# Vision transformer block: fp32 transposes of normalised tokens, high and low split out of their PSUM bank

## The chip, the cores and the metric

The kernel runs on one core of a Trainium2 chip. The metric is the device time of one execution in microseconds. A core has TensorE (matrix products; PE in the profile, with its weight loads as PEld), VectorE (DVE), ScalarE (ACT), GpSimd (POOL) and SyncE (SP), which here only issues DMAs. Each engine works through its own queue in order, and the queues meet in semaphores.

## The reference

A patch embedding, one attention layer and one feed-forward layer, for 128 images of 16 patches and one class token each, width E = 192, 12 heads of 16, hidden width 768:

```
w   = einsum('po,eco->ecp', pinv, proj_weight)      # 1024 -> 256 pixels per patch
h   = einsum('bcipjq,ecpq->bije', x, w) + proj_bias # (128, 16, 192)
h   = concat([cls_tok, h], axis=1)                  # (128, 17, 192)
qkv = layernorm(h) @ w_qkv + b_qkv
h   = h + (softmax(q k^T / 4) v) @ w_out + b_out
h   = h + gelu(layernorm(h) @ in_weight^T + in_bias) @ out_weight
```

All of it is in float32. The kernel computes the products after a layer norm in float32r, with operands split into a high part (the value rounded to float32r) and a low part (what is left): x w is taken as xh wh + xh wl + xl wh.

## The kernel before

The 128 images form G = 8 groups of 16 images, so 256 patch tokens (TILES = 2 tiles of 128) in each. Class tokens have the same embedding in all images; their part of the projections is done once, in 32 columns beside group 0, and they are carried to the end in a tile of their own (hbcls, cTc, h2c).

The order of every engine's work is written out by hand. After the folding of pinv into the weights (fold, eight steps) and a first stretch for groups 0 to 2 comes a loop over i = 0 to 7. Iteration i holds the attention of group i in two half steps s0 and s1 of eight images (scores, softmax_top, exp, p_transposes, p_out, pv, softmax_sum, context, c_transposes, c_out), the query, key and value projections of group p = i + 1 (project_group, qk_out, masks, values), the embedding of group a = i + 2 (embed_group, embedded, norm_stats_1, norm_1), the output projection, second layer norm and first feed-forward product of group d = i - 1 (out_proj, ffn1, gelu, low_gelu), and the second feed-forward product of group i - 2 (second_ffn, finished). In iterations 2 to 5 all of this takes part; iteration 1, 6 and 7 are exceptions in each engine's list. The last group's second layer norm is cut in two: one tile early (early_ffn), the other with the class tokens at the end.

The step of the change is the way from a normalised tile to its transposed high and low parts, once for the first layer norm (xn1, xs1, xT1) and once for the second (xn2, xs2, xT2):

1. VectorE: normalise writes xn (L827 to L832).
2. ScalarE: high copies xn to the float32r high part in xs (L658), one instruction of 384 columns for two tiles; high_1 (L714).
3. VectorE: low subtracts it from xn, the low part in xs (L834); low_1 (L918).
4. TensorE: turn (L289) transposes the 384 columns [high | low] of a tile in three 128x128 float32r pieces, the middle one of which holds 64 columns of each; turn_group (L430). The first tile's results go to one PSUM bank, the second tile's to another (turn_bank).
5. ScalarE: turn_out (L654) copies each bank to xT, one instruction of 384 columns per tile; turned_1 (L705).
6. TensorE: split_product (L263) takes five products per output. xT has three chunks of 128 rows: high 0 to 127; high 128 to 191 with low 0 to 63; low 64 to 191. The weights are laid out to match, as the host repeats them twice in a row (chunks, L1118): wqkv_hi and win_hi in three chunks, the low parts in two.

GpSimd takes the inverse root of the variance (rstd), adds the output bias to h_s (hb_s, 384 columns), and in iteration 0 subtracts the low parts of w2 (L1097, six instructions) and of win (L1103, eight of 192 columns). VectorE's masks (L866) write the keys six times, each through a head mask, into kbd; scores need them. SyncE carries the values over DRAM into vbd in twelve small DMAs per group (place_v, L218), which pv waits for. ScalarE's queue also issues the loads of groups 3 and 4 (load_x, L699).

## Time and profile before

| | |
|---|---|
| median of 3 runs | 224.06 us (223.97 to 224.38) |
| the profiled execution | 223.67 us |
| its span in the profile | 221.9 us |
| mean granted TensorE clock | 0.992 of full speed |
| HBM read, written | 14.56 MB, 3.27 MB |
| TensorE busy | 95% of the span |
| VectorE, ScalarE, GpSimd busy | 68%, 53%, 16% |

The span is what the profiler records from the first to the last instruction. Busy is the share of the span in which an engine has an instruction under way; matmuls are pipelined, so a matmul's own duration (250 to 350 ns) is longer than the distance to the next one, and what a matmul costs is that distance. A release in brackets at the end of a row says how long the engine stood idle ahead of it and whose instruction ended the wait.

### The profile page before, as it was taken

What the parts mean: (1) busy time and instruction counts of PE and PEld (TensorE: products, weight loads), DVE (VectorE), ACT (ScalarE), POOL (GpSimd) and SP (SyncE); (2) the same over time, 40 slices, a digit from 0 to 9 for tenths busy, and PEclk for the clock granted to TensorE, in tenths of its full rate; (3) what the DMA queues carried; (4) which work ended last, traced back from release to release, by engine and by line L of the source; (5) the groups of instructions that cost most, each with busy time, mean ns of one, the idle gap of its engine ahead of it and who ended that gap; (6) DMA issues with size and microseconds to landing.
All of it is one profiled execution on the core that took longest, in us unless ns stands there. A gap on an engine that the chain in (4) does not pass through costs nothing. (4 is left out here: it accounts for less than half of the span.)

```text
span 221.9 us, 5736 instructions
## 1 busy us (share of the span) xinstructions
PE 210.2 (95%) x2301; PEld 191.2 (86%) x2301; DVE 150.0 (68%) x379; ACT 118.0 (53%) x252; POOL 35.4 (16%) x46
## 2 busy tenths in 40 slices
PE   7999999888989999999999999999999998899994
PEld 3776999776889799999999999999999887789894
DVE  1004576766899686968696869687968777757634
ACT  2000404584347941894179517951795498276770
POOL 9002032329312001200130013001300100101000
PEclk9999999996999999999999999999999999999999
DMA  6979984226341130531220122002200031010001
GB/s 177 360 164 362 391 308 160 49 27 182 32 149 36 16 57 3 182 30 44 50 26 0 38 47 29 3 34 50 27 3 23 15 56 18 0 38 3 3 35 53
DMA packets 35226, 18.20 MB, mean 82 GB/s; under 512 B 27776, under 2 KB 32768, under 8 KB 35072
## 3 DMA queue, kind: packets, MB, share of 16 engines
q1 hardware_dynamic: 34144, 15.46, 26.9%
q10 hardware_dynamic: 1056, 2.38, 3.0%
q8 instruction: 18, 0.29, 0.6%
q14 instruction: 8, 0.07, 0.1%
HBM read 14.56 MB, written 3.27 MB: 80 GB/s over the span
## 5 line engine op out<-in xcount | busy, mean ns | idle before, releaser
L1076 POOL TENSOR_TENSOR rstd<-ve,mhalf 128x2 f32<-128x2 f32 (+1 forms) x18 | 12.6, 702 | 164.8 <-DVE ve L824 164.8
L659 ACT ACTIVATE xs<-xn 128x384 fp32r<-128x384 f32 (+1 forms) x18 | 9.1, 505 | 42.7 <-DVE xn L830 42.7
L261 PE MATMUL d<-wf,x_s 128*128 128x192 f32 x168 | 30.6, 333 | 0.6 <-DVE wf L893 0.6
L928 DVE TENSOR_TENSOR gl_lo<-pinv_s,gl_hi 128x512 fp32r<-128x512 f32 (+1 forms) x26 | 17.7, 682 | 17.6 <-ACT gl_hi L675 17.6
L261 PEld LDWEIGHTS d<-wf,x_s 128*128 128x128 f32 x168 | 27.2, 192 | 2.1 <-issue 1.1
L261 PE MATMUL d<-xT,win_hi 128*128 128x256 f32 x138 | 26.2, 286 | 0.0
L871 DVE TENSOR_SCALAR kbd<-kT,mask_s 96x544 f32<-96x544 f32 x48 | 22.1, 527 | 0.0
L261 PE MATMUL d<-w_s,gl_hi 128*128 128x384 f32 x90 | 21.5, 354 | 0.1
L261 PEld LDWEIGHTS d<-xT,win_hi 128*128 128x128 f32 x138 | 20.1, 188 | 1.3 <-ACT xT L655 0.3
L261 PE MATMUL d<-xT,wqkv_hi 128*96 128x256 f32 (+1 forms) x90 | 19.3, 294 | 1.0 <-ACT xT L655 1.0
L671 ACT ACTIVATE pinv_s<-d,bin_s 128x256 f32<-128x256 f32 x46 | 19.1, 465 | 1.1 <-PE d L261 1.0
L261 PE MATMUL d<-xT,win_lo 128*128 128x256 f32 x92 | 18.3, 280 | 0.0
L616 ACT ACTIVATE pexp<-ssub 128x408 f32<-128x408 f32 x16 | 8.7, 544 | 15.4 <-DVE ssub L845 15.3
L675 ACT ACTIVATE gl_hi<-pinv_s 128x512 fp32r<-128x512 f32 (+1 forms) x26 | 16.2, 624 | 0.8
L261 PEld LDWEIGHTS d<-w_s,gl_hi 128*128 128x128 f32 x90 | 15.2, 189 | 1.4 <-ACT gl_hi L675 0.4
L620 ACT ACTIVATE pT<-a_ps 102x512 f32<-102x512 f32 x15 | 9.0, 597 | 12.7 <-PE a_ps L334 12.7
L261 PE MATMUL a_ps<-vbd,pT 102*32 102x96 f32 x480 | 13.0, 249 | 2.7 <-issue 1.7
L261 PE MATMUL s_ps<-kbd,qT 96*32 96x102 f32 x512 | 15.1, 255 | 0.0
L261 PEld LDWEIGHTS a_ps<-vbd,pT 102*32 102x32 f32 x480 | 9.8, 109 | 5.7 <-issue 3.2
L261 PEld LDWEIGHTS d<-xT,win_lo 128*128 128x128 f32 x92 | 14.1, 188 | 0.0
L261 PEld LDWEIGHTS d<-xT,wqkv_hi 128*96 128x96 f32 x90 | 12.7, 162 | 1.1 <-ACT xT L655 1.1
L261 PEld LDWEIGHTS s_ps<-kbd,qT 96*32 96x32 f32 x512 | 12.1, 109 | 1.7 <-issue 1.7
(138 smaller groups left out, 435.8 us busy)
## 6 DMA issues: line engine op xcount, KB each, us to landing
x_s<-xt SPq DMA_DIRECT2D x6, 768.0 KB, 7.9
wt_s<-wt SPq DMA_DIRECT2D x8, 288.0 KB, 4.8
x_s<-xt ACTq DMA_DIRECT2D x2, 768.0 KB, 6.5
v_dram<-wt_s SPq DMA_DIRECT2D x8, 192.0 KB, 2.1
vbd<-v_dram SPq DMA_DIRECT2D x96, 16.0 KB, 2.0
out_p<-wt_s SPq DMA_DIRECT2D x8, 192.0 KB, 1.9
wt_s<-win SPq DMA_DIRECT2D x1, 1152.0 KB, 8.2
pinv_s<-pinvt SPq DMA_DIRECT2D x8, 128.0 KB, 5.2
```

Source lines behind the costliest of these rows:

```text
L261: return pe.matmul(out, lhsT, rhs, start=start, stop=stop)
L616: act.activation(pexp[:], ssub[:], ACT.Exp, scale=SCALE).then_inc(act_exp, 1)
L620: act.activation(pT[:, s % 2].rearrange("p a b q -> p (a b q)"), attn_bank(s)[0:HK, :], ACT.Copy).then_inc(act_pt, 1)
L659: return act.activation(xs[:, at:at + n, 0, :], xn[:, at:at + n, :], ACT.Copy)
L671: last = act.activation(raw[:, m * w:(m + 1) * w], src[:, m * w:(m + 1) * w], ACT.Gelu, bias=bin_s[:, c:c + 1])
L675: act.activation(gl[0][:, chunks[0]:chunks[0] + k, cols], raw[:, 0:k * w].rearrange("p (c n) -> p c n", c=k), ACT.Copy).then_inc(act_gh, 1)
L871: ins = dve.tensor_scalar(kbd[:, :, :, h * NT:(h + 1) * NT].rearrange("p a b t -> p (a b) t"), kT[:].rearrange("p a (b t) -> p (a b) t", t ...
L928: dve.tensor_tensor(gl[1][:, at, cols], gl_raw[:, n % 2, 0:k * w].rearrange("p (c n) -> p c n", c=k), gl[0][:, at, cols].bitcast(F32), ALU ...
L1076: pool.tensor_tensor(rstd[:, ln, at:at + n], ve[:, ln, at:at + n], mhalf[:, 0:n], ALU.pow).then_inc(pool_rstd, 1)
```

## The change

- The transposes (turn) take xn itself, in fp32: two per tile, columns 0 to 127 and 128 to 191. Both tiles go into one bank, which turned() reads as two chunks of up to 256 columns.
- ScalarE's high reads this bank and writes the high parts into xT: one instruction of 128 partitions and 256 columns and one of 64 partitions. VectorE's low then subtracts the high part from the same bank into xT, again two instructions. xs1, xs2, id_r and the copies and subtractions on them are gone.
- xT has other chunks: high 0 to 127; high 128 to 191 with low 128 to 191; low 0 to 127. The weights lie in wqkv_s and win_s, four chunks each (two high, two low), and the number of products stays five. wqkv and win come in three DMAs each, of two chunks' bytes instead of three. GpSimd's subtraction for win is four instructions of two chunks by 192.
- Products now wait for VectorE's low (dve_lo, dve_lo2) where they waited for ScalarE's copy; transposes wait for normalise (dve_xn, dve_xn2) where they waited for low, and for the bank to be read by low.
- The order changes: group 1's transposes stand between two projections of group 0, embed_group(3, 0) before scores of iteration 0 and embed_group(3, 1) after the second scores of iteration 0 (before: 3, 0 there and 3, 1 at the start of iteration 1); in iteration 0 exp(s0) comes before qk_out(p, 1) on ScalarE; load_x(4) comes after qk_out(0, 0); low_1 comes after the first softmax_top of an iteration and low_2 before the second softmax_sum.

```diff
-        def turn_bank(p, t):
-            return v_ps[t] if p >= 3 else d_ps[t + (2 if p == 2 else 0)]
+        def turn_bank(p):
+            return v_ps[1] if p >= 2 else d_ps[0]
 
         def embed_bank(a, t):
-            return v_ps[t] if a == 2 else d_ps[t + (2 if a == 1 else 0)]
+            return v_ps[t] if a == 2 or (a, t) == (3, 0) else d_ps[t + (2 if a == 1 else 0)]
+
...
-            sp.dma_start(win_raw, win).then_inc(win_in, 16)
+            sp.dma_start(win_raw[:, 0], win[:, 0]).then_inc(win_in, 16)
+            sp.dma_start(win_raw[0:EB, 1], win[0:EB, 1]).then_inc(win_in, 16)
+            sp.dma_start(win_raw[EB:P, 1], win[EB:P, 2]).then_inc(win_in, 16)
...
-            def split_product(out, hi, lo, cols, xT, n):
-
-                mm(out, hi[:, 0, cols], xT[:, 0, 0:n], True, False)
-                mm(out, lo[:, 0, cols], xT[:, 0, 0:n], False, False)
-                mm(out, lo[:, 1, cols], xT[:, 1, 0:n], False, False)
-                mm(out, hi[:, 1, cols], xT[:, 1, 0:n], False, False)
-                return mm(out, hi[:, 2, cols], xT[:, 2, 0:n], False, True)
+            def split_product(out, w, cols, xT):
+
+                mm(out, w[:, 0, cols], xT[:, 0], True, False)
+                mm(out, w[:, 2, cols], xT[:, 0], False, False)
+                mm(out, w[:, 1, cols], xT[:, 1], False, False)
+                mm(out, w[:, 3, cols], xT[:, 1], False, False)
+                return mm(out, w[:, 0, cols], xT[:, 2], False, True)
...
-            def turn(bank, xs, t):
-
-                src = xs[:, t].rearrange("p a e -> p (a e)")
-                for c in range(3):
-                    last = pe.transpose(bank[:, c * P:(c + 1) * P].bitcast(F32R), src[:, c * P:(c + 1) * P], id_r[:, :])
-                return last
+            def turn(bank, xn, t, at):
+
+                cols = slice(at * P, (at + 1) * P)
+                pe.transpose(turned(bank, 2 * P)[:, 0, cols], xn[:, t, 0:P], id_s[:, :])
+                return pe.transpose(turned(bank, 2 * P)[0:EB, 1, cols], xn[:, t, P:E], id_s[:, :])
...
+                pe.wait_ge(dve_lo, p + 1)
+                if f == 2 and v_early(p):
+                    pe.wait_ge(act_ct, 2)
+                    pe.wait_ge(dve_val, p)
...
-                pe.wait_ge(dve_lo, p + 1)
+                pe.wait_ge(dve_xn, p + 1)
                 if p == 0:
                     pe.wait_ge(dve_h, TILES)
                 if p == 1:
-                    pe.wait_ge(dve_val, 1)
+                    pe.wait_ge(dve_lo, p)
                 if p == 2:
-                    pe.wait_ge(act_qk, 2 * p)
+                    pe.wait_ge(dve_h, TILES * 3)
                 if p >= 3:
-                    pe.wait_ge(act_x2, p - 2)
-                turn(turn_bank(p, 0), xs1, 0)
-                turn(turn_bank(p, 1), xs1, 1).then_inc(pe_t1, 1)
+                    pe.wait_ge(dve_lo2, p - 2)
+                turn(turn_bank(p), xn1, 0, 0)
+                turn(turn_bank(p), xn1, 1, 1).then_inc(pe_t1, 1)
+
+            def turn_second(d):
+                pe.wait_ge(dve_xn2, d + 1)
+                pe.wait_ge(dve_lo, min(d + 3, G))
+                turn(v_ps[1], xn2, 0, 0)
+                turn(v_ps[1], xn2, 1, 1).then_inc(pe_t2, 1)
 
             def second_ffn(e, t):
...
-            for f in (1, 2, 0):
-                project_group(0, f)
+            project_group(0, 1)
+            project_group(0, 2)
+            turn_group(1)
+            project_group(0, 0)
+            embed_group(3, 0)
 
             for i in range(G):
                 prj, emb = i + 1 < G, i + 2 < G
                 p, a, d = i + 1, i + 2, i - 1
                 s0, s1 = STEPS * i, STEPS * i + 1
-                if i == 0:
-                    turn_group(p)
-                    project_group(p, 1)
-                if i == 1:
-                    embed_group(a, 1)
                 scores(s0)
                 if i == 0:
+                    project_group(p, 1)
                     project_group(p, 2)
                     project_group(p, 0)
                     p_transposes(s0)
                     scores(s1)
-                    embed_group(a + 1, 0)
+                    embed_group(a + 1, 1)
                     pv(s0)
                     p_transposes(s1)
                     c_transposes(s0)
@@ -495,7 +511,7 @@
                 pe.wait_ge(act_ct, STEPS * (d + 1))
                 pe.wait_ge(act_g, 3 * d)
                 if i == 1:
-                    pe.wait_ge(dve_h, TILES * a + 1)
+                    pe.wait_ge(dve_val, 2)
                 out_proj(d_ps[0], cT[:, d % 2], 0)
...
-                pe.wait_ge(act_x2, d + 1)
+                pe.wait_ge(dve_lo2, d + 1)
...
-            pe.wait_ge(act_x2, G)
+            pe.wait_ge(dve_lo2, G)
...
-            def turn_out(bank, xT, t):
-                return act.activation(xT[:, :, t * P:(t + 1) * P],
-                                      bank[:, 0:3 * P].rearrange("p (c t) -> p c t", c=3), ACT.Copy)
-
-            def high(xs, xn, n, at=0):
-                return act.activation(xs[:, at:at + n, 0, :], xn[:, at:at + n, :], ACT.Copy)
+            def high(xT, bank, cols):
+                src = turned(bank, cols.stop - cols.start)
+                act.activation(xT[:, 0, cols], src[:, 0], ACT.Copy)
+                return act.activation(xT[0:EB, 1, cols], src[0:EB, 1], ACT.Copy)
 
...
-            def turned_1(p):
+
+            def high_1(p):
                 act.wait_ge(pe_t1, p + 1)
                 if p >= 1:
                     act.wait_ge(pe_qk, 2 * p)
                     act.wait_ge(pe_v, p + 1)
-                for t in range(TILES):
-                    last = turn_out(turn_bank(p, t), xT1, t)
-                last.then_inc(act_x1, 1)
-
-            def high_1(a):
-                act.wait_ge(dve_xn, a + 1)
-                if a >= 1:
-                    act.wait_ge(pe_t1, a)
-                high(xs1, xn1, TILES).then_inc(act_hi1, 1)
+                high(xT1, turn_bank(p), slice(0, GT)).then_inc(act_x1, 1)
+
+            def high_2(d):
+                act.wait_ge(pe_t2, d + 1)
+                if d >= 1:
+                    act.wait_ge(pe_f1, 3 * d)
+                high(xT2, v_ps[1], slice(0, GT)).then_inc(act_x2, 1)
 
             high_1(0)
+            qk_out(0, 1)
+            high_1(1)
+            qk_out(0, 0)
             load_x(4)
-            turned_1(0)
-            high_1(1)
-            qk_out(0, 1)
...
+                    exp(s0)
                     qk_out(p, 1)
-                exp(s0)
...
+                if prj:
+                    high_1(p)
+                exp(s0)
                 p_out(s0)
-                if i == 1:
...
-                if not emb:
+                if not emb or i == 1:
                     c_out(s0)
-                if i == 1:
-                    c_out(s0)
-                act.wait_ge(pe_t2, d + 1)
-                if d >= 1:
-                    act.wait_ge(pe_f1, 3 * d)
-                turn_out(v_ps[0], xT2, 0)
-                turn_out(v_ps[1], xT2, 1).then_inc(act_x2, 1)
+                high_2(d)
...
-            def low(xs, xn, n, at=0):
-
-                return dve.tensor_tensor(xs[:, at:at + n, 1, :], xn[:, at:at + n, :],
-                                         xs[:, at:at + n, 0, :].bitcast(F32), ALU.subtract)
+            def low(xT, bank, cols):
+
+                src = turned(bank, cols.stop - cols.start)
+                dve.tensor_tensor(xT[:, 2, cols], src[:, 0], xT[:, 0, cols].bitcast(F32), ALU.subtract)
+                return dve.tensor_tensor(xT[EB:P, 1, cols], src[0:EB, 1], xT[0:EB, 1, cols].bitcast(F32), ALU.subtract)
...
-            def low_1(a):
-                dve.wait_ge(dve_xn, a + 1)
-                dve.wait_ge(act_hi1, a + 1)
-                low(xs1, xn1, TILES).then_inc(dve_lo, 1)
+            def low_1(p):
+                dve.wait_ge(act_x1, p + 1)
+                low(xT1, turn_bank(p), slice(0, GT)).then_inc(dve_lo, 1)
+
+            def low_2(d):
+                dve.wait_ge(act_x2, d + 1)
+                low(xT2, v_ps[1], slice(0, GT)).then_inc(dve_lo2, 1)
 
             def low_hidden(n, chunks, cols):
...
             norm_stats_1(0)
+            dve.wait_ge(act_cls_x, 1)
+            low(xT1, d_ps[3], slice(GT, GT + CW)).then_inc(dve_cls_lo, 1)
             norm_1(0)
             dve.wait_ge(pe_v, 1)
             dve.tensor_tensor(vcls[:], s_ps[0:CW, 0:E], spread[0:CW, 3, :], ALU.add).then_inc(dve_cls_val, 1)
-            low_1(0)
             for t in range(TILES):
                 embedded(1, t)
             norm_stats_1(1)
+            low_1(0)
             norm_1(1)
-            embedded(2, 0)
-            low_1(1)
-            embedded(2, 1)
+            for t in range(TILES):
+                embedded(2, t)
             values(0)
             masks(0)
+            low_1(1)
             norm_stats_1(2)
...
                     values(p)
+                if i == 1:
+                    values(p)
+                low_2(d)
                 summed = softmax_sum(s1)
                 if emb:
                     norm_1(a)
-                if i == 1:
-                    values(p)
                 if prj:
...
+            dve.wait_ge(act_x2, G)
+            low(xT2, d_ps[0], slice(GT, GT + P)).then_inc(dve_lo2, 1)
...
-                    for c in range(2):
-                        for n in range(4):
-                            at = slice(n * E, (n + 1) * E)
-                            ins = pool.tensor_tensor(win_lo[:, c, at], win_raw[:, c, at], win_hi[:, c, at].bitcast(F32),
-                                                     ALU.subtract)
+                    for n in range(4):
+                        at = slice(n * E, (n + 1) * E)
+                        ins = pool.tensor_tensor(win_s[:, 2:4, at], win_raw[:, :, at], win_s[:, 0:2, at].bitcast(F32),
+                                                 ALU.subtract)
                     ins.then_inc(pool_w, 1)
```

## Rows read from the trace of the kernel before

**Rows 1.** The page, part 1: busy us, share of the span, instructions

```profile
PE 210.2 (95%) x2301; PEld 191.2 (86%) x2301; DVE 150.0 (68%) x379; ACT 118.0 (53%) x252; POOL 35.4 (16%) x46
```

**Rows 2.** Windows: us, then busy us of PE, PEld, DVE, ACT, POOL, clock, DMA

```profile
80.00:100.00 20.00, 20.00 (x258) 18.78 (x257) 15.64 (x41) 11.87 (x27) 2.36 (x3) 1.00 0.30 71
```

**Rows 3.** Timeline of one iteration: start us, us, engine, line, operation, tiles, count

```profile
108.52 2.22 PE L261 MATMUL d<-wf,x_s 128*128 128x192 f32 x12
...
110.44 0.76 PE L293 MATMUL v<-id_r,xs 128*128 128x128 f32 x6
...
111.04 0.61 PE L357 MATMUL a_ps<-id_s,wt_s 128*96 128x128 f32 x4
```

**Rows 4.** Instruction groups by form: busy us, mean ns of one | idle before

```profile
L655 ACT ACTIVATE xT<-v 128x384 fp32r<-128x384 f32 x24 | 10.4, 487 | 3.2 <-PE v L293 3.2
...
L836 DVE TENSOR_TENSOR xs<-xn,xs 128x384 fp32r<-128x384 f32 x16 | 9.0, 560 | 1.5 <-ACT xs L659 1.5
...
L659 ACT ACTIVATE xs<-xn 128x384 fp32r<-128x384 f32 x16 | 8.4, 524 | 25.8 <-DVE xn L830 25.8
...
L629 ACT ACTIVATE cT<-a_ps 96x256 f32<-96x256 f32 x15 | 5.5, 368 | 0.4 <-PE a_ps L357 0.4
...
L906 DVE TENSOR_TENSOR h_s<-d,spread 128x192 f32<-128x192 f32 x14 | 4.8, 354 | 4.7 <-PE d L261 3.9 <-DVE xn L830 0.8
...
L880 DVE TENSOR_TENSOR wt_s<-v,spread 128x384 f32<-128x384 f32 x4 | 2.2, 557 | 0.0
```

**Rows 5.** Timeline of the start, up to the scores of iteration 1

```profile
34.28 1.00 POOL L1092 TENSOR_TENSOR hb_s<-h_s,spread 128x384 f32<-128x384 f32 x1
...
34.42 1.26 DVE L830 TENSOR_SCALAR xn<-h_s,mv,rstd 128x192 f32<-128x192 f32 x2 [0.89 <-POOL rstd L1076]
...
38.46 2.55 DVE L871 TENSOR_SCALAR kbd<-kT,mask_s 96x544 f32<-96x544 f32 x6
...
50.73 0.87 PE L261 MATMUL a_ps<-vbd,pT 102*32 102x96 f32 x32 [1.72 <-issue]
...
51.78 5.66 POOL L1103 TENSOR_TENSOR win_lo<-wt_s,win_hi 128x192 fp32r<-128x192 f32 x8
...
52.13 4.30 DVE L871 TENSOR_SCALAR kbd<-kT,mask_s 96x544 f32<-96x544 f32 x6
...
57.14 0.94 PE L261 MATMUL s_ps<-kbd,qT 96*32 96x102 f32 x32
...
58.38 0.64 PE L357 MATMUL v<-id_s,wt_s 128*96 128x128 f32 x4 [0.29 <-DVE wt_s L861]
```

**Rows 6.** Windows in the gap at 49 us and behind it

```profile
48.90:50.70 1.80, 0.11 (x1) 0.00 (x0) 0.36 (x1) 1.80 (x2) 1.80 (x5) 1.00 0.98 71
...
52.00:54.00 2.00, 2.00 (x26) 1.35 (x28) 2.00 (x4) 1.05 (x3) 2.00 (x4) 0.50 0.98 390
```

**Rows 7.** Timeline at the start of iteration 2

```profile
75.15 0.70 PE L293 MATMUL v<-id_r,xs 128*128 128x128 f32 x6 [0.41 <-DVE xs L836]
...
76.74 0.19 PEld L261 LDWEIGHTS d<-w_s,gl_hi 128*128 128x128 f32 x1 [0.44 <-ACT gl_hi L675]
```

**Rows 8.** Timeline of iterations 6 and 7

```profile
178.04 0.19 PEld L261 LDWEIGHTS d<-xT,win_hi 128*128 128x128 f32 x1 [0.30 <-ACT xT L655]
...
193.19 0.54 ACT L616 ACTIVATE pexp<-ssub 128x408 f32<-128x408 f32 x1 [1.17 <-DVE ssub L845]
...
193.67 0.70 PE L293 MATMUL v<-id_r,xs 128*128 128x128 f32 x6 [0.93 <-DVE xs L836]
...
195.52 0.36 DVE L1029 TENSOR_TENSOR h<-d,hb_s 128x192 f32<-128x192 f32 x1 [0.24 <-PE d L261]
...
196.75 0.56 DVE L861 TENSOR_TENSOR wt_s<-a_ps,rinv 128x384 f32<-128x384 f32 x1
...
197.89 0.60 PE L357 MATMUL a_ps<-id_s,wt_s 128*96 128x128 f32 x4
```

**Rows 9.** Timeline of the tail

```profile
210.07 0.38 PE L261 MATMUL a_ps<-xT,win_hi 128*128 128x256 f32 x1 [0.25 <-ACT xT L655]
```

166 lines of the change are left out of this document (66 added, 100 removed).

## The prediction

> **What bounds the kernel now.** I read the page's busy times first, then windows, then the timeline of one iteration, then the timeline of both ends. TensorE is busy 210.2 of 221.9 us [rows 1]. In the windows from 80 to 160 us it is busy 20.00 of every 20 us (one of four such windows is shown), VectorE 15.64, ScalarE 11.87, at granted clock 1.00 [rows 2]. So from iteration 2 to iteration 6 only work taken off TensorE moves the end; VectorE and ScalarE count there only where they become late. At both ends TensorE stands still in places: 1.72 us ahead of the first attention-times-values product at 50.73 [rows 5], 0.41 us ahead of the token transposes of iteration 2 and 0.44 at 76.74 [rows 7], 0.30 at 178.04 and 0.93 at 193.67 [rows 8], 0.25 in the tail [rows 9]. There the order of the queues decides. The profiled execution took 223.67 us, its span and 1.8 us around it. I add on that base. The median of the runs shown is 224.06, 0.39 more, and goes on at the end.
>
> **Part 1, TensorE.** Per two tiles six fp32r transposes become four fp32 ones. The six start at 110.44 and what follows at 111.04 [rows 3]: 0.60 at most, and by the row's own 0.76 with 0.26 of pipeline at least 0.50; I take 0.52. The new form, fp32 over 128 moving columns, stands in the trace with 96 stationary columns: four span 0.61 with the last one's pipeline of about 0.28 in it, so 0.11 apart, 0.44 for four. Saved: 0.08 per group. The side on which I know nothing is a 128-column fp32 weight load. Above: fp32 matmuls with such loads are (2.22 - 0.33)/11 = 0.17 apart [rows 3], and if every other transpose cost that, a group would take 0.56 and lose 0.04. Below: at the 0.087 of the fp32r form (0.52/6) a group would save 0.17. I take 0.11, the row of the same operation. On the saturated stretch lie ten groups, -0.8 (ends +0.4 and -1.8). The products keep their number and widths.
>
> **Part 2, ScalarE.** Removed per group: two copies xT of 487 ns, 0.38 apart, and one copy xs of 524 [rows 4], about 1.4 us. Added: two copies out of PSUM, 256 wide; the 96x256 one took 368 [rows 4], the pair about 0.65 (ends: 0.5 overlapped, 0.74 end to end). ScalarE gets 0.75 us lighter per group. Where it sets a start, that helps: the second FFN product of iteration 2 waited for gl_hi at 76.74 [rows 7].
>
> **Part 3, VectorE.** Removed: one xs subtraction of 560. Added: two subtractions 256 wide with one input in PSUM. From 354 for 192 columns and 557 for 384 out of PSUM [rows 4], 256 columns are 0.42, and the pair, overlapped by 0.1, is 0.75 (ends 0.7 and 0.84): 0.2 to 0.3 more per group. In the steady middle 0.4 to 0.5 per iteration more on 15.64 of 20 is hidden by TensorE. But the place changes too. The subtraction stood in front of the transposes, now it stands behind ScalarE's copy. VectorE's queue is in order: while low_2 waits for the transpose and for high_2, softmax_sum, norm_1, masks and the context of the second half step wait behind it, and TensorE's c_transposes wait for that context. In iterations 2 to 5 the layer norm's statistics stand before low_2 and cover the wait.
>
> **Part 4, the start.** Both halves of the third embedding are pulled ahead (about 2 us of matmuls each, as the 2.22 in [rows 3]), into the idle times before 50.73. TensorE then has nothing to do from the end of the second half step's values product (I reckon 53.6: 50.73, 0.9, the transposes, ScalarE's copy and again 0.9) until scores of iteration 1, which need the masks. VectorE builds these from 52.13, in 4.30 us instead of the 2.55 of the undisturbed set at 38.46, because GpSimd works on win_lo beside it [rows 5]. Scores ran at 57.14, when the masks were just done: the embedding that filled the wait before is gone, and the wait isn't. GpSimd's part changes from eight 192-wide subtractions (5.66/8 = 0.71 apart) to four 384-wide ones. A mask got through once per GpSimd instruction: six masks in 4.30 is 0.72 each. And a normalise of two took 1.26 behind a 384-wide GpSimd instruction of 1.00 [rows 5], so the wait is for the whole instruction. Half of that 1.00 is a 192-wide one alone, 0.50, and the pair costs 0.22 above it; with 384-wide ones a mask goes every 1.2 us. GpSimd also starts later, since ScalarE reaches the w2 copy later, so about three masks fall beside small and two beside large instructions: 52.0 + 3 x 0.75 + 2 x 1.2 + 0.4 gives 57.0 (ends: 55.9 if a mask gets in anywhere, 58.7). That is 57.14 again. Context and c_transposes follow at 58.4 as before. So 4 us of work pulled ahead bring nothing there.
>
> Beside it stands the clock. After the gap at 49 us (TensorE busy 0.11 of 1.80) the granted clock was 0.50 from 52 to 54 [rows 6], the 1.2 GHz level of 1.2 and 2.4. The new gap is over 3 us, and I expect the low level behind it, in scores, c_transposes and out_proj. The 0.94 us of scores, the 0.64 of c_transposes [rows 5] and out_proj would take up to twice their time. Bounds for the stage: -0.9 (no low clock, and the one before gone) and +1.4; I take +0.8. low_1 of the next group, now ahead of the residual add, is in it with 0.3.
>
> At the start of iteration 2 the transposes no longer wait for VectorE's xs (0.41), nor the FFN product for gl_hi (0.44 on the weight load, of which I count 0.3, since that load runs ahead of its product) [rows 7]: -0.75 with one group's transposes.
>
> DMAs: three for wqkv and three for win instead of one each, two fewer chunks to carry, four more issues on SyncE, ahead of load_x(1), load_x(2) and the class token's store. They are hidden behind the folding and ahead of a store that waits for VectorE. ScalarE's load_x(4) moves behind qk_out(0, 0) and is not needed before iteration 2. I count nothing; if the cover went, it would be the 1.72 us at 50.73 again, in full.
>
> **Part 5, iteration 6.** ffn1 started at 178.04, 0.30 after it could, on ScalarE's xT [rows 8]. Now ScalarE's pair of 0.65 replaces the two copies, but 0.75 of low_2 follow: 178.3. +0.25.
>
> **Part 6, iteration 7.** On the old clock: exp of the last half step ends at 193.73, c_out takes 0.37, high_2 runs to 194.75, low_2 to 195.5. Behind low_2 wait softmax_sum and finished, which ran from 193.73 to the residual add at 195.52, 1.55 without its wait of 0.24. The add is at 197.05, the context 1.23 later (196.75 - 195.52), at 198.3, and c_transposes go from 197.89 to 198.9 [rows 8]. The transposes gain 0.93 by not waiting for xs, but the context isn't made any earlier by it. +1.0.
>
> **Part 7, tail.** early_ffn now needs the subtraction behind low_gelu, +0.3. In the last ffn1 the wait of 0.25 for xT [rows 9] is followed by a 0.75 pair, against one xs stage less; about even.
>
> Sum: -0.8 + 0.8 - 0.75 + 0.25 + 1.0 + 0.3 = +0.8, and +0.15 for semaphores of the added stage that I can't place: 223.67 + 0.95 + 0.39 = 225.0 us.
>
> **A rule weighed.** GpSimd and VectorE, by the rows: a mask and a 192-wide instruction together take 0.72, less than the 0.42 (2.55/6) and 0.50 one after the other [rows 5]. The Trainium skill, SBUF — State Buffer, section "SBUF: two separate sides", says that the shared ports are an exclusive lock held for the whole instruction and the loser fully blocks. By that rule a mask with a 384-wide one costs 1.42 instead of 1.2, the masks end about 0.4 later, and the sum would be 225.4. The trace agrees on who waits, by the 1.26, and not on the full length of the pair.
>
> **Rivals.** (B) The other side: masks don't pay for the longer GpSimd instructions. They end before 56.0, scores start with them, the gap is a microsecond shorter and the clock stays at 1.00. Then the start gives -0.95 in place of +0.8. From masks ending before about 56.4 this decides, since everything after is chained to it. For it: less GpSimd time in all, fewer bytes. Against: the 1.26 of the normalise. 225.0 - 1.75 = 223.2 us. (C) The waits of parts 5 to 7 are covered, because high_2 comes earlier than I think or VectorE's pair overlaps: 225.0 - 1.3 = 223.7, no measurable change. Against it: the order in the code puts softmax_sum behind low_2. (D) All gets its bad end: low clock in two stretches running, masks to 58.7, the 128-column fp32 load at 0.17: +0.6, +0.5, +0.8, giving 226.9. That the change doesn't do what it says can't be: the transposes' type and number are in the code.
>
> **Chances.** A (as summed, 224.5 to 225.8) 0.45, B 0.24, C 0.18, D 0.13. A measurement tells 0.2%, 0.45 us, from no change. Faster takes B and a little of C: 0.24. Same takes most of C and A's lower edge: 0.2. Slower: 0.56. The range holds A and C and most of B and D: 222.9 to 226.7.
>
> **What would show it.** Right: fp32 transposes 0.11 apart; masks of iteration 1 that end near 57 beside four GpSimd instructions of 1.2 us; a TensorE gap of over 3 us ahead of scores, and a low clock behind it; softmax_sum in iteration 7 that starts after low_2, and c_transposes there a microsecond later relative to scores of iteration 7; windows of 20.00 in the middle as before. Wrong: scores of iteration 1 before 56.4, or c_transposes of iteration 7 without an idle time before them.

## The result and the profile after

The changed kernel took 227.97 us (median of 4 runs, 226.84 to 229.40) beside 224.01 of the kernel before: ratio 1.0189, 95% interval 1.0118 to 1.0261. Run once more, unchanged, it took 228.32, ratio 1.0136 (1.0075 to 1.0197). (A ratio is formed over all executions and is not the quotient of the two medians.) It is slower by some 3 to 4 us; the forecast was 225.0 with a range up to 226.7.

The page of the profiled execution (228.41 us, span 226.6), part 1, to be read against [rows 1]:

```profile
PE 209.9 (93%) x2267; PEld 191.2 (84%) x2267; DVE 152.3 (67%) x397; ACT 105.0 (46%) x235; POOL 34.5 (15%) x42
```

TensorE's busy time is the same as before to 0.3 us, and the span is 4.7 longer. So the loss is idle time, and slow matmuls hide any gain in the busy time. Where it lies is read from the starts of the same work in both timelines. Half step s is the first (even s) or second half of iteration s/2; "values product" is attention times values.

| From, to | before | after | change |
|---|---|---|---|
| start, embedding of group 0 | 22.28 | 22.95 | +0.67 |
| to scores of half step 0 | 19.87 | 21.47 | +1.60 |
| to its values product | 8.58 | 8.27 | -0.31 |
| to scores of half step 2 (iteration 1) | 6.41 | 7.74 | +1.33 |
| to scores of half step 4 (iteration 2) | 16.66 | 18.56 | +1.90 |
| to scores of half step 12 | 90.28 | 89.22 | -1.06 |
| to scores of half step 15 (iteration 7) | 25.27 | 24.87 | -0.40 |
| to the last ffn1 | 20.72 | 21.72 | +1.00 |
| to the end | 11.80 | 11.80 | 0.00 |
| span | 221.87 | 226.60 | +4.73 |

Five microseconds are lost before iteration 2, of which I had forecast 0.8; the iterations up to scores(15) then give back 1.5, and the rest costs 1.0.

The first two rows belong together. In the kernel after, scores(0) start 18.07 behind the start of ScalarE's copy of wqkv (26.35 to 44.42), and by 18.07 to 18.09 in the traces of runs 1, 2, 4, 7, 8 and 9 too, whenever the embedding began. So the whole +2.27 up to scores(0) comes by way of that copy.

**The first loss**, ScalarE's timeline at the class token, after:

```profile
25.05 1.28 ACT L694 ACT_TABLE_LOAD   x1 [25.05 <-DMA wqkv_raw<-wqkv]
26.35 1.16 ACT L694 ACTIVATE wqkv_s<-wqkv_raw 128x1152 fp32r<-128x1152 f32 x1
```

And before:

```profile
2.14 1.28 ACT L686 ACT_TABLE_LOAD   x1 [2.14 <-issue]
5.36 0.31 ACT L686 ACTIVATE id_r<-id_s 128x128 fp32r<-128x128 f32 x1 [1.94 <-DMA bqkv_s<-bqkv]
...
23.44 1.64 ACT L690 ACTIVATE wqkv_hi<-wqkv_raw 128x1728 fp32r<-128x1728 f32 x1 [0.53 <-DMA wqkv_raw<-wqkv]
```

ScalarE's function table is loaded at its first activation. Before, that was the small copy of the identity, id_r, which the change removes because nothing needs it any more; the load lay at 2.14, in idle time. After, the first activation is the copy of wqkv, and the load begins only when wqkv has landed. Besides, wqkv lands 1.6 us later. SyncE's queue shows how that can be:

```profile
10.99 0.43 SPq L213 DMA_DIRECT2D wqkv_raw<-wqkv  x1
11.47 3.90 SPq L214 DMA_DIRECT2D wqkv_raw<-wqkv  x1
15.41 1.56 SPq L215 DMA_DIRECT2D wqkv_raw<-wqkv  x1
17.01 1.21 SPq L205 DMA_DIRECT2D x_s<-xt  x2
```

An issue takes 0.43 at first, and then one takes 3.90 (second column: us); I read that as a queue that is full, which is argued and not shown. Before, all of wqkv was issued at 10.92 and the long issue, 3.50, was that of x(1), which nobody missed. After, it is that of the second of wqkv's three pieces. TensorE then waits 1.77 for the class token's columns at 31.05.

**The second and third loss**, VectorE, GpSimd and TensorE ahead of iteration 1, after, to be read against [rows 5]:

```profile
54.09 6.28 DVE L852 TENSOR_SCALAR kbd<-kT,mask_s 96x544 f32<-96x544 f32 x6
```
```profile
51.91 3.56 POOL L1076 TENSOR_TENSOR w_s<-wqkv_raw,w_s 128x192 fp32r<-128x192 f32 x6 [4.64 <-ACT w_s L736]
55.43 4.64 POOL L1081 TENSOR_TENSOR win_s<-wt_s,win_s 128x384 fp32r<-128x384 f32 x4
```
```profile
54.82 0.87 PE L264 MATMUL v<-vbd,pT 102*32 102x96 f32 x32
60.43 1.61 PE L264 MATMUL s_ps<-kbd,qT 96*32 96x102 f32 x32 [4.74 <-DVE kbd L852]
61.97 1.09 PE L361 MATMUL v<-id_s,wt_s 128*96 128x128 f32 x4
```

The masks start 1.96 later and take 6.28 instead of 4.30. TensorE has nothing to do for 4.74 us, and the work behind the gap is slow: 1.61 for scores that took 0.94, 1.09 for c_transposes that took 0.64. The windows give the clock (busy us of PE, PEld, DVE, ACT, POOL, then granted clock):

```profile
60.00:62.00 2.00, 1.57 (x33) 1.28 (x33) 1.72 (x4) 0.00 (x0) 0.07 (x1) 0.53 0.35 32
62.00:64.00 2.00, 2.00 (x12) 1.78 (x10) 1.17 (x2) 0.50 (x3) 0.00 (x0) 0.50 0.73 88
64.00:66.00 2.00, 2.00 (x7) 2.00 (x7) 1.20 (x3) 1.03 (x3) 0.00 (x0) 0.50 0.75 310
66.00:68.00 2.00, 2.00 (x14) 1.88 (x14) 1.31 (x5) 0.60 (x1) 0.00 (x0) 0.77 0.03 12
```

The clock is at 0.50, the 1.2 GHz level, for 6.8 us, from about 60 to 67. Before it was there for 3.4 us, from about 52 [rows 6], in work that the masks held up anyway.

**The gain**, one group's transposes in the steady part:

```profile
115.49 0.27 PE L295 MATMUL v<-id_s,xn 128*128 128x128 f32 x1
115.60 0.27 PE L296 MATMUL v<-id_s,xn 128*64 128x128 f32 x1
115.70 0.27 PE L295 MATMUL v<-id_s,xn 128*128 128x128 f32 x1
115.81 0.27 PE L296 MATMUL v<-id_s,xn 128*64 128x128 f32 x1
115.92 0.60 PE L361 MATMUL a_ps<-id_s,wt_s 128*96 128x128 f32 x4
```

Four in 0.43, from 115.49 to 115.92; the six before took 0.60 from start to next start [rows 3].

**Iteration 7**, VectorE and TensorE, against [rows 8]:

```profile
198.19 0.42 DVE L817 TENSOR_TENSOR xT<-v,xT 128x256 fp32r<-128x256 f32 x1 [1.48 <-ACT xT L666]
198.63 0.42 DVE L818 TENSOR_TENSOR xT<-v,xT 64x256 fp32r<-64x256 f32 x1
199.08 0.58 DVE L832 TENSOR_REDUCE ssum<-pexp 128x24 f32<-128x408 f32 x1
```
```profile
200.75 1.40 PE L264 MATMUL d<-xT,win_s 128*128 128x256 f32 x10 [0.80 <-DVE wt_s L919]
202.23 0.64 PE L361 MATMUL a_ps<-id_s,wt_s 128*96 128x128 f32 x4
```

softmax_sum (L832) stands behind low_2 (L817, L818), and so does finished(5, 1), for whose L919 TensorE's ffn1 waits 0.80.

### The profile page after: what moved, and what is told of

It is laid out like the page before. It is cut to its first block, busy times and chain, and to the rows that moved or that the text cites. A ratio compares the mean times of both kernels' runs of the same rounds, so it can differ in the third digit from the quotient of the medians.

```text
span 226.6 us, 5666 instructions
## 1 busy us (share of the span) xinstructions
PE 209.9 (93%) x2267; PEld 191.2 (84%) x2267; DVE 152.3 (67%) x397; ACT 105.0 (46%) x235; POOL 34.5 (15%) x42
## 4 chain that ended last, share of the span: by engine, by line
PE 64%; DVE 14%; ACT 7%; SPq 6%; DMA 4%; issue 3%; POOL 1%; ACTq 0%; DVEq 0%
PE d L264 40%; PE v L264 7%; PE s_ps L264 5%; PE a_ps L264 5%; DMA wqkv_raw<-wqkv 4%; DVE kbd L852 3%; ACT pinv_s L678 2%; PE a_ps L361 2%; PE a_ps L338 2%; SPq L214 2%; SPq L208 2%; SPq L209 2%; DVE st L800 1%; PE v L295 1%; ACT gl_hi L682 1%
## 5 line engine op out<-in xcount | busy, mean ns | idle before, releaser
L264 PE MATMUL d<-xT,win_s 128*128 128x256 f32 x230 | 29.5, 283 | 1.3 <-DVE wt_s L919 0.8
L264 PEld LDWEIGHTS d<-xT,win_s 128*128 128x128 f32 x230 | 27.6, 188 | 2.6 <-issue 1.0
L911 DVE TENSOR_TENSOR gl_lo<-pinv_s,gl_hi 128x512 fp32r<-128x512 f32 (+1 forms) x26 | 17.6, 681 | 17.7 <-ACT gl_hi L682 17.7
L264 PE MATMUL d<-wf,x_s 128*128 128x192 f32 x156 | 28.0, 331 | 0.6 <-DVE wf L874 0.6
L264 PEld LDWEIGHTS d<-wf,x_s 128*128 128x128 f32 x156 | 25.1, 190 | 1.8 <-DVE wf L874 1.0
L852 DVE TENSOR_SCALAR kbd<-kT,mask_s 96x544 f32<-96x544 f32 x48 | 24.1, 570 | 0.0
L264 PE MATMUL d<-xT,wqkv_s 128*96 128x256 f32 (+1 forms) x150 | 21.5, 289 | 0.0
L264 PE MATMUL s_ps<-kbd,qT 96*32 96x102 f32 x512 | 15.7, 263 | 5.0 <-DVE kbd L852 4.7
L264 PEld LDWEIGHTS d<-xT,wqkv_s 128*96 128x96 f32 x150 | 18.2, 162 | 0.3 <-issue 0.2
L264 PEld LDWEIGHTS s_ps<-kbd,qT 96*32 96x32 f32 x512 | 12.6, 112 | 6.8 <-DVE kbd L852 5.0
L694 ACT ACT_TABLE_LOAD x1 | 1.3, 1283 | 25.1 <-DMA wqkv_raw<-wqkv 25.1
L264 PE MATMUL d<-wout_s,cT 96*128 96x192 f32 x60 | 12.4, 353 | 0.0
```

The lines of the kernel that those rows point to most:

```text
L264: return pe.matmul(out, lhsT, rhs, start=start, stop=stop)
L852: ins = dve.tensor_scalar(kbd[:, :, :, h * NT:(h + 1) * NT].rearrange("p a b t -> p (a b) t"), kT[:].rearrange("p a (b t) -> p (a b) t", t ...
L911: dve.tensor_tensor(gl[1][:, at, cols], gl_raw[:, n % 2, 0:k * w].rearrange("p (c n) -> p c n", c=k), gl[0][:, at, cols].bitcast(F32), ALU ...
```

## The experiments

Theory: the start is lost in four places that one can repair one by one: the table load, the three DMAs, the longer GpSimd instructions beside the masks, and the empty TensorE with the low clock behind it; iteration 7 is lost to the order of VectorE's queue. Rivals: the start is hidden by other chains, so that a repair uncovers the next wait; or the clock decides and not the waits. Each edit is on the kernel after, unless said. All times are medians, and the numbers of a trace are those of one profiled execution. Of the repairs in runs 1 to 9 only that of run 7 lies clear of both measurements of the kernel after; runs 1 to 3 lie below the first (1.0118 to 1.0261) and overlap the second (1.0075 to 1.0197), and runs 4, 8 and 9 overlap both, so that what those show is read from their traces.

**1. The table load early.**

```
 act.wait_ge(small_in, 16 * 3)
+act.activation(warm_s[:], id_s[:], ACT.Copy)
 act.wait_ge(wqkv_in, 16 * 3)
```

> The kernel after, with one small ScalarE Copy (128x128 out of the identity) placed ahead of the wait on the wqkv transfers. Theory (the table load stands behind the first activation's wait): in the kernel after, the profile has ScalarE's table load at 25.05, 1.28 us long, and the wqkv copy at 26.35; here the load falls before 20 us, the copy starts within 0.1 of the wqkv landing, and everything of the start up to scores(0) comes about 1.3 us earlier (44.42 to 43.1). Of this I expect about 1.0 us at the end (masks(1) and the gap before scores(2) still stand): 227.0 beside 228.0 for the kernel after. Rival (the start is hidden behind SyncE's and VectorE's chains anyway): the table load moves but scores(0) stays at 44.4 within 0.3, and the end too.

Measured: 226.34 us, ratio to the kernel before 1.0071 (1.0035 to 1.0108). ScalarE's timeline:

```profile
2.13 1.28 ACT L694 ACT_TABLE_LOAD   x1 [2.13 <-issue]
5.41 0.31 ACT L694 ACTIVATE warm_s<-id_s 128x128 fp32r<-128x128 f32 x1 [1.99 <-DMA bqkv_s<-bqkv]
24.65 1.16 ACT L696 ACTIVATE wqkv_s<-wqkv_raw 128x1152 fp32r<-128x1152 f32 x1 [18.93 <-DMA wqkv_raw<-wqkv]
```

The copy starts the moment wqkv lands, where it started 1.30 behind that, and scores(0) follow 18.09 later, at 42.74 instead of 44.42. Of these 1.68, 1.3 are the table load; the other 0.4 are wqkv's landing at 24.65, which with three DMAs lies between 24.25 and 25.05 over the traces. The table load was on the path. The rival that the start is hidden falls. The clock was again low for 6.8 us.

**2. One DMA each for wqkv and win**, laid out in two chunks in memory.

```
-sp.dma_start(wqkv_raw[:, 0], wqkv[:, 0]).then_inc(wqkv_in, 16)
-sp.dma_start(wqkv_raw[0:EB, 1], wqkv[0:EB, 1]).then_inc(wqkv_in, 16)
-sp.dma_start(wqkv_raw[EB:P, 1], wqkv[EB:P, 2]).then_inc(wqkv_in, 16)
+sp.dma_start(wqkv_raw[:], wqkv).then_inc(wqkv_in, 16)
```

> The kernel after, with wqkv and win laid out in two chunks, so that each comes in one DMA instead of three. Theory (three DMAs hold up SyncE's queue and land late): wqkv lands at about 23.4 as in the kernel before instead of 25.05, the table load then begins there, and the start comes 1.6 us earlier (wqkv copy 26.35 to 24.7, scores(0) 44.42 to 42.8); the embedding of group 0 also begins 0.3 to 0.7 earlier (22.95 to about 22.4). End: 1.3 to 1.6 us less than the kernel after, about 226.5. Rival (the two chunks share the DMA engines with x, so the number of DMAs does not matter): wqkv lands at 25 still and nothing moves.

Measured: 225.81 us, ratio 1.0045 (1.0006 to 1.0085). wqkv is there 2 us earlier, and the table load with it:

```profile
23.04 1.28 ACT L690 ACT_TABLE_LOAD   x1 [23.04 <-DMA wqkv_raw<-wqkv]
24.34 1.16 ACT L690 ACTIVATE wqkv_s<-wqkv_raw 128x1152 fp32r<-128x1152 f32 x1
```

scores(0) come at 42.42, 2.00 earlier and again 18.08 behind the start of the copy. With one DMA wqkv is there at 23.14 at the latest in six traces, with three at 24.25 at the earliest in eight, so the rival falls. The edit changes the number of the DMAs and the layout in memory at once; which of the two counts is not separated. The clock was low for 3.4 us in this trace, not 6.8.

**3. Both, and nothing else.**

> The kernel after, with the two repairs of the start together and nothing else: one DMA for wqkv and one for win, and a small ScalarE Copy ahead of the wqkv wait. Theory (table load 1.3 and landing 1.6 are two losses that add): the wqkv copy starts at 23.1, scores(0) near 41.6 (44.42 in the kernel after, 42.4 with one DMA alone, 42.7 with the Copy alone); masks(1) and the gap ahead of scores(2) stay, with a stretch at clock 0.5; the end near 225.0. Rival (one covers the other): scores(0) at 42.4, the end 225.8 as with one DMA alone.

Measured: 225.62 us, ratio 1.0081 (1.0052 to 1.0110). The wqkv copy starts at 22.63, before the embedding of group 0 (23.16) does; from the embedding to scores(0) it is 19.56, and 19.54 to 19.56 in the four later traces that hold both repairs (runs 11 to 14). The copy alone would have allowed scores(0) at 22.63 + 18.08 = 40.71, and they came at 42.72: once wqkv is early enough, the embeddings themselves are the path. Measured from the embedding, the two losses together are 21.47 - 19.56 = 1.9, less than the 1.3 of the table load and the 2.0 of run 2, as only what sticks out behind the embedding's path counts. Neither text had it right. The time missed the theory's 225.0 by 0.6; the stretch at low clock was again 6.8 us.

**4. GpSimd's win subtraction in eight narrow instructions.**

```
-for n in range(4):
-    ... pool.tensor_tensor(win_s[:, 2:4, at], win_raw[:, :, at], ...)
+for c in range(2):
+    for n in range(4):
+        ... pool.tensor_tensor(win_s[:, 2 + c, at], win_raw[:, c, at], ...)
```

> The kernel after, with GpSimd's subtraction for the low part of win in eight instructions of 128x192 instead of four of 128x2x192. Theory (a masks instruction of VectorE and GpSimd's instruction beside it hold each other up, and the longer GpSimd one costs more): masks(1), 6.28 us in the kernel after, falls to about 4.3 as before; the idle of TensorE ahead of scores(2), 4.74 us, falls to about 2.7, the stretch at clock 0.5 behind it from 6.8 to 3.4 us, and the end comes 2.0 us earlier by the gap and up to 1.2 more by the clock: about 225. Rival (the number of elements decides, not the size of one instruction): masks(1) stays near 6.3 and the end near 228.

Measured: 227.10 us, ratio 1.0121 (1.0078 to 1.0164).

```profile
54.00 4.68 DVE L852 TENSOR_SCALAR kbd<-kT,mask_s 96x544 f32<-96x544 f32 x6
```

The masks are 1.60 shorter than in the first trace of the kernel after and 0.94 shorter than in its second (5.62, run 6), where three of them fell beside wide instructions and not four. One beside a narrow instruction goes every 0.75, one beside a wide one every 1.15. So the width of a GpSimd instruction counts. The gap of TensorE is 3.13 (4.74 and 4.08 in the kernel after). In the trace scores(4) come 2.6 earlier, of which 0.9 is a low stretch of 3.4 instead of 6.8; the median is only 0.9 lower, and by the ratios it is not told apart from the kernel after. The length of the low stretch differs between executions of one kernel, and a median mixes its cases.

**5. The same the other way round: the kernel before, with the four wide instructions.**

> The kernel before, with that one step alone: four GpSimd instructions of 128x2x192 for the low part of win instead of eight of 128x192. Theory: masks(1) rises from 4.30 to about 6.3 us, the gap ahead of scores(2) grows by 2 us, the stretch at clock 0.5 doubles from 3.4 to 6.8 us, and the end comes about 2.5 to 3 later: 226.7 beside 224.0. Rival (the masks are not hurt, as in my rival B): 224.0 within 0.4. If the gap grows but the clock stretch does not, the end comes 2 later and no more.

Measured: 226.27 us beside 224.14, ratio 1.0074 (1.0030 to 1.0119), so about 1.7 to 2.1 later; in the traces the end is 0.8 later.

```profile
52.51 4.86 DVE L871 TENSOR_SCALAR kbd<-kT,mask_s 96x544 f32<-96x544 f32 x6
```

My 6.3 was wrong: only three masks instructions fell beside wide ones, and TensorE's embedding still lay over the wait, so that scores(2) came 0.28 later. The width costs 0.9 to 1.6 us of masks in the new order and 0.6 in the old. That the median lost more than the trace goes with the clock: none of the ten executions had a mean granted clock above 0.992, and 14 of the 31 of the kernel before in the same measurement had 0.997 or more.

**6. The kernel after, once more.**

> The kernel after, unchanged, to see how far its start and its clock repeat: seven variants of it so far had stretches at clock 0.5 ahead of the first 68 us of 6.8, 3.4 or 0 us. Theory (the length of the stretch belongs to this schedule): again 6.8 us behind the gap ahead of scores(2), scores(4) near 79.0, median 227 to 228. Rival (it differs from run to run of one kernel): another length, and scores(4) 0.8 to 1.7 earlier with it; the spread of the times over 10 runs would then be that of the stretch, 225.5 to 229.

Measured: 228.32 us (226.95 to 228.69). The low stretch of 6.8 us ahead of 68 us is back, and there was another one that no trace had so far, at 32 to 36 us:

```profile
30.00:34.00 4.00, 2.97 (x15) 2.97 (x16) 2.66 (x10) 0.00 (x0) 1.66 (x2) 0.75 0.89 302
34.00:38.00 4.00, 4.00 (x23) 3.98 (x22) 1.50 (x6) 0.21 (x1) 1.15 (x2) 0.83 0.25 101
```

It lies behind the wait for the class token's columns (2.15 us here) and costs 1.7: scores(0) start 19.75 behind the start of the copy of wqkv (26.32 to 46.07), not 18.07. Both texts have a part: the 6.8 repeats, and the clock elsewhere differs between executions of one kernel.

**7. GpSimd's win subtraction only after the masks.**

```
 pool.wait_ge(act_w, 3)
+pool.wait_ge(dve_k, 2)
```

> The kernel after, with one more wait on GpSimd: its subtraction for the low part of win begins only once masks(1) are through. Theory (the four 128x2x192 instructions beside the masks hurt them): four of the six masks instructions fall from 1.15 us each towards 0.42 to 0.75, masks(1) from 6.28 to about 3.5, the gap ahead of scores(2) from 4.74 to about 2.5; the win part is ready 5 us later, by about 64, before ffn1 asks for it at 69: end about 225 beside 228. With the eight narrower instructions masks(1) were 4.7 and the end 227.1, so I now give the clock half: if the stretch at 0.5 stays 6.8 us, 226. Rival (the masks are slow beside any GpSimd instruction and scores(2) waits for something else next): scores(2) gains under 1 us and the end stays at 227.5.

Measured: 224.48 us, ratio 1.0027 (0.9992 to 1.0063), the largest gain of one edit.

```profile
53.54 3.41 DVE L852 TENSOR_SCALAR kbd<-kT,mask_s 96x544 f32<-96x544 f32 x6
```
```profile
57.10 3.87 POOL L1082 TENSOR_TENSOR win_s<-wt_s,win_s 128x384 fp32r<-128x384 f32 x4 [1.68 <-DVE kbd L852]
```
```profile
56.00:60.00 4.00, 2.32 (x42) 1.86 (x43) 3.37 (x8) 0.84 (x4) 2.90 (x4) 1.00 0.30 27
60.00:64.00 4.00, 3.62 (x59) 3.38 (x61) 3.51 (x12) 2.10 (x5) 1.67 (x3) 1.00 0.51 89
```

The gap is 1.88, and in this trace no stretch at low clock follows: scores(2) to scores(4) take 16.85. They take 17.7 with a low stretch of 3.4 (runs 2 and 4) and 18.6 with one of 6.8 that begins at most 0.7 ahead of scores(2) (the kernel after, runs 3 and 9). Where 1.8 or 2.6 of the 6.8 lay in the idle time ahead of scores(2), they take 18.11 (run 6) and 17.76 (run 1). So a stretch at 0.50 costs about a quarter of that part of it that lies in the work behind scores(2): 0.85 for 3.4 us, 1.7 where nearly all of 6.8 does. scores(4) stand at 73.85, the kernel before has them at 73.80. The profiled execution was the fastest of ten, though: eight of them had a mean granted clock of 0.992 or less, as executions with a low stretch have, so that the median of 224.48, 0.5 under the theory's 225, is not the price of a kernel without one.

**8. The embedding back behind the values product.** embed(3, 1), the second tile's embedding of the fourth group, behind pv(1) on TensorE, and its copy-out behind context(1) on VectorE.

> The kernel after, with one move undone: in iteration 0 embed(3,1), 2.2 us of TensorE, stands again behind pv(1) as in the kernel before and not ahead of pv(0), and its copy-out stands again behind context(1) on VectorE. Theory (the move left TensorE empty while masks(1) run, and the clock fell just behind it, where TensorE sets the pace): the idle ahead of scores(2) falls from 4.74 to about 2.5; scores(2) itself is set by the masks and starts near 60 still, perhaps 0.3 earlier; what changes is the stretch at clock 0.5 behind it, from 6.8 to 3.4 or none, worth 1.2 to 2 us by scores(4): end 226. Rival 1 (the clock stretch is the same however the idle is split): scores(4) at 79.0 as in the kernel after, end 228. Rival 2 (masks(1) are earlier too since VectorE's copy of the embedding is out of the way of context(0)): scores(2) 1 us earlier, end 225.

Measured: 226.58 us, ratio 1.0107 (1.0067 to 1.0147).

```profile
51.71 0.87 PE L264 MATMUL a_ps<-vbd,pT 102*32 102x96 f32 x32 [2.23 <-issue]
...
55.71 2.49 PE L264 MATMUL d<-wf,x_s 128*128 128x192 f32 x12
58.66 0.95 PE L264 MATMUL s_ps<-kbd,qT 96*32 96x102 f32 x32 [0.46 <-DVE kbd L852]
```

The 4.74 us of idle become 2.23 ahead of the values product and 0.46 ahead of scores(2). The clock is then low from about 53 to 56 (0.61 in the window 52 to 56) and full from scores(2) on: 16.85 to scores(4), as in run 7. The slow stretch is half as long and lies where the masks hide it. The theory holds in this, but it isn't shown that the place alone did it: the idle is smaller too, 2.69 in place of 4.98 with the 0.24 ahead of the values product. scores(2) came 1.8 earlier, 1.6 of that from a start 0.8 earlier and masks 0.8 shorter by where GpSimd's wide instructions fell, so the time is no pure measure of the edit.

**9. Iteration 7: low_2 behind softmax_sum and finished.**

> The kernel after, with one change in iteration 7: the split of the second normalised group (low_2) comes behind softmax_sum(15) and finished(5,1) on VectorE. Theory (head of line on VectorE in iteration 7): softmax_sum(15), at 6.00 us behind scores(15) in the kernel after (199.08 against 193.08), moves 0.85 earlier, the 0.80 that ffn1(0) waits on finished(5,1) goes; but ffn1 itself needs low_2 and waits for that instead, so the end gains 0.3 and not 0.85. Rival (low_2 is needed first by ffn1, and ffn1 stands ahead of c_transposes(15) on TensorE): ffn1 starts later, the end comes 0.3 later. Either way the 4 us are not here: scores(15) stays where it is.

Measured: 226.09 us, ratio 1.0093 (1.0050 to 1.0137). Up to scores(15) it is the kernel after (192.95 beside 193.08), with the low stretch of 6.8 us too. Then:

```profile
197.19 0.58 DVE L832 TENSOR_REDUCE ssum<-pexp 128x24 f32<-128x408 f32 x1 [0.61 <-ACT pexp L625]
```
```profile
199.74 1.45 PE L264 MATMUL d<-xT,win_s 128*128 128x256 f32 x10
201.24 0.64 PE L361 MATMUL a_ps<-id_s,wt_s 128*96 128x128 f32 x4
```

scores(15) to the last ffn1 take 20.86 instead of 21.72: 0.86, not the 0.3 I expected. low_2 is done by 199.5, while TensorE is still in the values product, so ffn1 does not miss it.

**10. Every transpose of a normalised group twice.**

> The kernel after with every transpose of a normalised group issued twice: eight fp32 transposes of 128 columns where it has four. Theory (in the steady iterations TensorE sets the pace and each of these transposes is worth its pitch, 0.109): each iteration, with two groups, grows by 2 x 4 x 0.109 = 0.87 us, scores(4) to scores(12) from 89.21 to 92.7, and ten groups behind the start give 4 us at the end: 231 to 232. Rival (the transposes lie beside waits of ScalarE and VectorE): under half of that.

Measured: 232.22 us, ratio 1.0333 (1.0287 to 1.0379). scores(4) to scores(12) take 92.24 instead of 89.21. That is 3.03 for 32 more transposes, 0.095 each: in the steady part a transpose costs nearly its whole pitch. The end is 3.9 later than that of the kernel after in the same measurement (228.32, run 6).

**11. Four repairs together** (1, 2, 7 and 9).

> The kernel after with the table load ahead of the wqkv wait, one DMA for wqkv and one for win, GpSimd's win subtraction behind masks(1), and low_2 behind softmax_sum(15) in iteration 7. Theory (these are separate losses that add): scores(0) at 41.3 (table 1.3 and landing 1.6 off 44.42), scores(2) at 55 to 56, the end at 223, one us below the kernel before, since the steady iterations are 0.36 us shorter each. Rival (each only uncovers the next wait): what e1 and e2 each gave, 1.7 and 2.0 at scores(0), is the same 2 us, scores(0) stays at 42.4, and the end is 225.

Measured: 222.20 us, ratio 0.9891 (0.9855 to 0.9926), 2.0 under the 224.22 of the kernel before in the same measurement. scores(0) at 41.58 and scores(2) at 54.67 are near the theory's numbers. Masks 2.89, gap 1.35; yet the clock fell behind it (3.4 us), and scores(2) to scores(4) took 18.46, of which 1.32 is a wait for the values' DMA at 62.53.

**12. Those four, and the embedding back.**

> The kernel of the four repairs together (222.2), and embed(3,1) back behind pv(1) besides. Theory (with the masks repaired the gap ahead of scores(2) is only 1.35 us, so filling it with 2.2 us of embedding lengthens the way to scores(2) by what sticks out, but the 0.73 ahead of pv(0) was idle too): scores(2) within 0.5 of 54.67, the end within 0.4 of 222.2. Rival (the idle ahead of pv(0) grows by the whole 2.2 us, as it did by 2.0 in the kernel with this edit alone, and masks(1) are done before the embedding is): scores(2) at 55.7, end 223.2.

Measured: 220.61 us, ratio 0.9814 (0.9769 to 0.9859). scores(2) come 1.3 later than in run 11, at 55.98, as the rival said; but the low stretch now lies from 50.9 to 54.3, where the masks run from 50.80 to 54.19, and what follows runs at full clock: 16.26 to scores(4), 2.20 less than in run 11. Of these 1.32 is the wait for the values' DMA, which is gone, so the clock is at most the rest.

```profile
50.00:52.00 2.00, 1.91 (x27) 1.13 (x19) 1.68 (x3) 1.24 (x2) 2.00 (x5) 0.72 0.88 361
52.00:54.00 2.00, 2.00 (x35) 1.72 (x35) 2.00 (x5) 0.45 (x2) 0.65 (x1) 0.50 0.28 93
54.00:56.00 2.00, 2.00 (x14) 1.77 (x12) 1.54 (x4) 0.00 (x0) 1.66 (x2) 0.92 0.36 33
```

Both texts missed: the end is 1.6 earlier, as the gain is behind scores(2). Beside the kernel before the step is the same (0.9891 to 0.9814).

**13. Run 11, and a small Gelu ahead of ffn1's wait in iterations 1 and 7.**

> The kernel of the four repairs together (222.2), and a small ScalarE Gelu (128x128) ahead of the wait on ffn1 in iteration 1 and in iteration 7. Theory (a table load stands behind the wait of the first activation that needs it, here the gelu as there the copy of wqkv): the table load of 70.49 moves in front of the wait, the 0.92 us that second_ffn stands at 75 goes, and in iteration 7 gl_hi comes up to 1.3 us earlier; the end 0.9 to 1.5 earlier, 221.0. Rival (ScalarE has no 1.5 us free ahead of the wait): the load moves and what follows does not, 222.2.

Measured: 220.56 us, ratio 0.9813 (0.9754 to 0.9873).

```profile
70.16 1.28 ACT L763 ACT_TABLE_LOAD   x1
71.45 0.31 ACT L763 ACTIVATE warm_s<-id_s 128x128 fp32r<-128x128 f32 x1
71.67 0.82 ACT L675 ACTIVATE pinv_s<-d,bin_s 128x256 f32<-128x256 f32 x2
```

The stall in second_ffn (1.07 on the weight load, 0.76 on the product in run 11) is gone, scores(4) to scores(12) take 88.21 instead of 89.18. In iteration 7 nothing moved (12.93 from scores(15) to early_ffn, beside 12.91).

**14. Everything.**

> All repairs together: table load early, one DMA each for wqkv and win, GpSimd's win subtraction behind masks(1), low_2 behind softmax_sum(15) in iteration 7, embed(3,1) behind pv(1), and a small Gelu ahead of ffn1's wait in iterations 1 and 7. Theory (the place of embed(3,1) and the table load of the gelu are two losses): 220.6 less the 0.9 of second_ffn, 219.7, which is 2% under the kernel before. Rival (the 1.6 us that the Gelu kernel gained were mostly chance in its start): 220.5.

Measured: 220.63 us, ratio 0.9857 (0.9811 to 0.9903). The forecast was 219.7, the rival's 220.5 came. It is not told apart from runs 12 and 13. In its trace both gains are there (16.22 and 88.07), and from the embedding of group 0 to the end it needs 195.7, where run 12 needs 197.2. But its embedding started at 23.49, not 21.90, for the reason in the last section. Runs 12 to 14 thus lie 1.4 to 1.9% under the kernel before, and further under the kernel after.

## Why the prediction was wrong, step by step

The direction was right and the size was not: +0.95 was forecast and about +4 came, +4.73 between the two traces. By stretches of the trace:

| Stretch | forecast | measured |
|---|---|---|
| up to scores(0) | 0 | +2.27 |
| to scores(4) (Part 4, masks, gap and clock) | +0.8 | +2.92 |
| to scores(15) (Parts 1 and 5, start of iteration 2) | -1.3 | -1.46 |
| to the end (Parts 6 and 7) | +1.3 | +1.00 |

The +0.15 for semaphores had no place, so it stands in no row.

- **DMAs counted at nothing** (Part 4). This is the first step that failed. "Hidden behind the folding" was said of three issues; the second of them took 3.90, and wqkv landed at 25.05 instead of at 23.44. The prediction named the risk in half a sentence, "if the cover went", and gave it neither a term nor a chance. The cover had to be checked for the transfer's reader, ScalarE's copy, which had waited 0.53 for it already.
- **The table load** stood in no part, and neither did the removal of the id_r copy, 0.31 us of ScalarE in idle time that also carried the load. Run 1: 1.3. Together the two are 1.9 of the +2.27 (run 3); the other 0.36 is that the embedding began 0.67 later, less the 0.31 by which the new order is shorter (19.56 for 19.87).
- **Masks** (Part 4). The price was right: a masks instruction beside a wide one was 1.15 apart, I had taken 1.2. The count was not: I had two beside wide ones, there were four (three in the second trace). Counted from scores(0), GpSimd begins w_s 1.17 later than before (7.49 beside 6.32) and the masks begin 0.31 earlier (9.67 beside 9.98). That is the new order and not the late start, for with the start repaired (run 3) three still fall beside wide ones and the masks take 5.62:

```profile
52.08 5.62 DVE L850 TENSOR_SCALAR kbd<-kT,mask_s 96x544 f32<-96x544 f32 x6
```

  Forecast 57.0 for their end, measured 60.4; 2.27 of the difference is the start.
- **The gap and the clock** (Part 4). Both came as forecast, "over 3 us" and a low level behind it. The price was too small: scores(2) to scores(4) alone grew by 1.90, where the whole stretch from scores(0) had +0.8. Run 7 without a low stretch needs 16.85. So the clock is 1.7 of it, and the rest is 0.2.
- **Start of iteration 2** (-0.75). This did not come: from scores(4) to scores(6) it is 23.15 before and 23.19 after. The 0.41 ahead of the transposes went, and the wait of the weight load for gl_hi grew from 0.44 to 1.09. The table load ahead of the first gelu lies 2.6 to 2.7 ahead of scores(4) in both, and TensorE arrives at the product 0.6 sooner, so what it won it waits. A lighter ScalarE doesn't shorten that; run 13 does (22.04).
- **Part 1, transposes.** Mechanism right, pitch of the new ones right (0.109, taken 0.11). The saving was mis-sized: I took 0.52 for the old six, a row reckoned down by its pipeline, where the next start was 0.60 away. 0.17 per group instead of 0.08; iterations 3 to 5 are 0.35 to 0.40 shorter each. Run 10 shows that such pitches reach the end. That the third row of the table agrees is luck: this gain, too small in the sum, stood in for the 0.75 that did not come.
- **Part 5.** Right in kind: the weight load of iteration 6's ffn1 waits 0.70 instead of 0.30, +0.40 for +0.25.
- **Parts 6 and 7.** The order of VectorE's queue was read rightly, and the sum of +1.00 is near +1.3. But the +1.0 for c_transposes of iteration 7 was +0.61 (9.15 behind scores(15) beside 8.54), and the other 0.39 came behind them. TensorE's wait also stood elsewhere: 0.80 ahead of ffn1(0), for finished(5, 1) behind low_2, of which I had priced only the context. Behind ffn1 the c_transposes follow at once, which the prediction had named as a sign of being wrong. The 0.93 that the transposes no longer wait for xs became 0.97 ahead of p_transposes. Run 9 takes 0.86 back.
- **Rivals.** B, that the masks are not hurt, is wrong (runs 4 and 7). C, that the waits of parts 5 to 7 are covered, is wrong by the +1.00. D had the right direction and came to 226.9, with a low clock in two stretches running and masks to 58.7; the first happened and the masks ran even to 60.4; its 128-column fp32 load did not. Its chance of 0.13 was too small, and none of the four allowed a loss ahead of 50 us.

The prediction weighed a rule of the Trainium skill (SBUF — State Buffer, "SBUF: two separate sides"), by which VectorE and GpSimd take their shared ports as an exclusive lock for a whole instruction and the other fully blocks; the Trainium skill says it of a VectorE instruction in a 2-port mode or with two inputs in SBUF, and no run here tests that condition. Alone, a masks instruction goes every 0.42 [rows 5] and a wide GpSimd one every 0.97 (3.87/4 in run 7); held for the whole of each, the pair is 1.39. Measured: 1.15. Each is slowed by the other, but the pair is shorter than the two in a row; the measurement decides.
